# Integers of gate and up values made by GpSimd in a quantising pass

**Profile.** One profiled execution on the slowest core, in us unless ns is written; L12 is line 12 of the kernel. 1 busy time (PEld: TensorE's weight loads), 2 busy tenths in 40 slices (PEclk: granted clock), 3 DMA queues, 4 the chain that ended last, 5 costly groups with the idle time before them and its releaser, 6 DMA issues. The chain is left out here.

```text
span 2316.4 us, 24640 instructions
## 1 busy us (share of the span) xinstructions
PE 1842.8 (80%) x8481; PEld 1019.5 (44%) x8548; DVE 1463.6 (63%) x2747; ACT 846.5 (37%) x1504; POOL 291.5 (13%) x358
## 2 busy tenths in 40 slices
PE   7679998582388999858999787578848998899793
PEld 6435454241252333324455555346624554544463
DVE  5477775535857777458876373578776665499405
ACT  1245545245626666612110123311125555422320
POOL 2001112000001111220000000000003444200202
PEclk9889999796698999969999898889978999999797
DMA  6232220000016222000000100000035330000001
GB/s 209 48 76 69 67 57 16 1 0 0 10 60 164 72 69 55 1 0 0 1 1 0 52 3 0 0 1 0 1 109 97 78 88 22 1 0 0 1 0 37
DMA packets 88845, 85.01 MB, mean 37 GB/s; under 512 B 13701, under 2 KB 83859, under 8 KB 88468
## 3 DMA queue, kind: packets, MB, share of 16 engines
q1 hardware_dynamic: 87138, 79.25, 13.3%
q10 hardware_dynamic: 1586, 4.21, 0.6%
HBM read 62.44 MB, written 20.97 MB: 36 GB/s over the span
## 5 line engine op out<-in xcount | busy, mean ns | idle before, releaser
L1124 ACT ACTIVATE a_pt<-a_ps 128x512 f32<-128x512 f32 (+1 forms) x608 | 326.9, 579 | 269.8 <-PE a_ps L637 130.9
L884 DVE TENSOR_REDUCE a_nmf<-a_ps 128x2 f32<-128x1024 f32 (+2 forms) x224 | 253.9, 1145 | 93.6 <-PE a_ps L623 48.5
L620 PE MATMUL a_ps<-a_ks_,a_qs 96*128 96x512 bf16 (+3 forms) x768 | 256.5, 346 | 50.6 <-POOL a_qs L1168 11.7
L637 PE MATMUL a_ps<-a_qs,a_ks_ 128*128 128x512 bf16 (+3 forms) x712 | 230.3, 331 | 4.7 <-POOL a_qs L1168 3.3
L1928 PE MATMUL m_r_ps<-m_wq,m_r_xfb 128*128 128x512 f32 x384 | 179.3, 615 | 3.3 <-DVE m_r_prod L2265 3.3
L658 PE MATMUL a_ps<-a_pt,a_vsb 128*32 128x512 f32 (+3 forms) x1536 | 164.1, 499 | 7.2 <-POOL a_pt L1175 3.5
L637 PEld LDWEIGHTS a_ps<-a_qs,a_ks_ 128*128 128x128 bf16 x768 | 75.4, 99 | 188.2 <-ACT a_pt L1124 86.5
L1168 POOL COPY a_qs<-a_mrow 32x2048 bf16<-32x2048 bf16 x48 | 91.3, 1902 | 490.5 <-ACT a_mrow L1062 489.6
L874 DVE CUSTOM_DVE_ANT_0 a_ps<-a_ps,a_maskb 128x128 f32<-128x128 f32 (+3 forms) x256 | 119.1, 520 | 44.6 <-PE a_ps L620 34.9
L620 PEld LDWEIGHTS a_ps<-a_ks_,a_qs 96*128 96x128 bf16 x768 | 75.6, 100 | 117.4 <-DVE a_nmf L884 41.2
L2942 PE MATMUL i_s_ps<-i_s_xfb,i_wx 128*128 128x512 f32 x256 | 115.8, 595 | 0.0
(11 more groups left out here) (465 smaller groups left out, 3551.3 us busy)
## 6 DMA issues: line engine op xcount, KB each, us to landing
a_qs<-a_scratch SPq DMA_DIRECT2D x288, 64.0 KB, 2.9
a_ks_<-a_scratch SPq DMA_DIRECT2D x288, 64.0 KB, 3.0
a_scratch<-a_hib SPq DMA_DIRECT2D x48, 128.0 KB, 1.8
a_scratch<-a_midb SPq DMA_DIRECT2D x48, 128.0 KB, 1.9
a_scratch<-a_lob SPq DMA_DIRECT2D x48, 128.0 KB, 1.8
tok_x1b<-in_xT SPq DMA_DIRECT2D x2, 2048.0 KB, 9.9
m_wq<-in_m_wqkv ACTq DMA_DIRECT2D x1, 3072.0 KB
tok_x0b<-in_xT SPq DMA_DIRECT2D x4, 512.0 KB, 7.8
```

Of the source, the lines that this page charges most:

```text
L620: mm = nc.tensor.matmul(s.ps[:, bank, o:o + W], qs[x.g][0:R, j * T + t * P:j * T + (t + 1) * P], ks[x.g][0:R, j * T:j * T + W], start=True ...
L637: mm = nc.tensor.matmul(s.ps[:, bank, o:o + W], ks[x.g][:, j * T + kt * P:j * T + (kt + 1) * P], qs[x.g][:, j * T + q0:(j + 1) * T], start ...
L884: nc.vector.tensor_reduce(nm[x.par][:, first:first + n_], scores, AX.X, ALU.max).then_inc(s["mx"], 1)
L1124: nc.scalar.activation(to, copy_rows(s.ps[:, bank, 0:heads * (T - q0)], T - q0), ACT.Exp).then_inc(s["ex"], 1)
```

**Old kernel.**

- time, median of 3 runs: 2314.8 us (2312.96 to 2315.4)
- the profiled execution's own time: 2318.32 us
- its span in the profile: 2316.4 us
- TensorE busy: 1842.8 us (80%)
- VectorE busy: 1463.6 us (63%)
- ScalarE busy: 846.5 us (37%)
- GpSimd busy: 291.5 us (13%)
- mean granted TensorE clock: 0.902

**Computes.**

```python
def act_qdq(x):
    qmax = 2.0 ** (ACT_BITS - 1) - 1.0          # ACT_BITS = 16
    scale = jnp.maximum(jnp.max(jnp.abs(x)) / qmax, 1e-12)
    return jnp.clip(jnp.round(x / scale), -qmax - 1.0, qmax) * scale

def fixed_qdq_u16(x):
    scale = 1.0 / 65536.0
    return jnp.clip(jnp.round(x / scale), 0.0, 65535.0) * scale

x = act_qdq(x)
up = act_qdq(x @ lpbq_dequant(w_up).T)
gate = act_qdq(x @ lpbq_dequant(w_gate).T)
sig = fixed_qdq_u16(jax.nn.sigmoid(gate))
gate = act_qdq(gate * sig)
o = act_qdq(gate * up)
return o @ lpbq_dequant(w_down).T
```

**Modification.** Of the 12 chunks of gate integers, VectorE makes the first three and GpSimd the other nine; before, VectorE made ten and ScalarE two. All 12 chunks of up integers are made by GpSimd, written as int16 into the first half of their own chunk of U; before, VectorE made eight and ScalarE four, into a pair of buffers. GpSimd runs ahead: three gate chunks, then one gate and one up chunk in turn; it stops after nine up chunks for the all-reduce that ends the first loop, then makes the last three. The gate scale is announced to the other engines before the up scale is worked out. ScalarE computes one sigmoid of a single column at the start of the stage.

```diff
@@ -1500,46 +1500,70 @@
             W = 1024
             NW = FT * N // W
             Gi = big.enter_context(nc.sbuf_tensor("f0_Gi", [P, FT * N], I16))
-            with stage(k, "f0q", ["dve", "sc", "gi", "ga", "sig", "sq", "g2", "ua", "ua_act", "g3", "o", "m", "all"],
+            with stage(k, "f0q", ["dve", "sc", "gi", "gp", "ga", "sig", "sq", "g2", "ua", "g3", "o", "m", "all"],
                        [("sigb", 2 * W, F32), ("sqb", 2 * W, U16), ("gab", 2 * W, I16), ("mx", NW, F32),
-                        ("mo", NW, F32), ("m1", 2, F32)]) as s:
+                        ("mo", NW, F32), ("m1", 2, F32), ("warm", 1, F32)]) as s:
                 def part(v, n):
                     return v[:, n * W:(n + 1) * W]
 
-                gate_by_act, up_by_act = (5, 9), (3, 5, 7, 9)
+                def up_integers(n):
+                    return part(U, n).bitcast(I16)[:, 0:W]
+
+                by_vector = 3
 
                 @s.block.gpsimd
                 def _(pool):
                     clear_retired(k, pool)
-                    for i, m in enumerate(("maxs", "maxo")):
+                    pool.wait_ge(s["sc"], 1)
+
+                    def gate(n):
+                        nc.gpsimd.tensor_scalar(part(Gi, n), part(G, n), col["rg"], None, ALU.mult).then_inc(s["gp"], 1)
+
+                    def up(n):
+                        nc.gpsimd.tensor_scalar(up_integers(n), part(U, n), col["ru"], None, ALU.mult).then_inc(s["ua"], 1)
+
+                    for n in range(by_vector, by_vector + 3):
+                        gate(n)
+                    pool.wait_ge(s["sc"], 2)
+                    def largest(i, m):
                         pool.wait_ge(s["m"], i + 1)
                         nc.gpsimd.partition_all_reduce(col[m], s["m1"][:, i:i + 1], P, bass.bass_isa.ReduceOp.max
                                                        ).then_inc(s["all"], 1)
+
+                    for n in range(NW):
+                        if n + by_vector + 3 < NW:
+                            gate(n + by_vector + 3)
+                        if n == 9:
+                            pool.wait_ge(s["ua"], n)
+                            largest(0, "maxs")
+                        up(n)
+                    largest(1, "maxo")
 
                 @s.block.vector
                 def _(dve):
                     ch = Chain(dve, s["dve"])
                     scale(ch, "maxg", col["sx"], "sg", "rg")
+                    dve.sem_inc(s["sc"], 1)
+                    for n in range(by_vector):
+                        nc.vector.tensor_scalar(part(Gi, n), part(G, n), col["rg"], None, ALU.mult).then_inc(s["gi"], 1)
                     scale(ch, "maxu", col["sx"], "su", "ru")
                     dve.sem_inc(s["sc"], 1)
 
-                    def gate_integers(n):
-                        if n < NW and n not in gate_by_act:
-                            nc.vector.tensor_scalar(part(Gi, n), part(G, n), col["rg"], None, ALU.mult
-                                                    ).then_inc(s["gi"], 1)
-
-                    for n in range(3):
-                        gate_integers(n)
+                    def integers_made(n):
+                        if n < by_vector:
+                            dve.wait_ge(s["gi"], n + 1)
+                        else:
+                            dve.wait_ge(s["gp"], n + 1 - by_vector)
+
                     for n in range(NW):
                         sq, ga = part(s["sqb"], n % 2), part(s["gab"], n % 2)
-                        gate_integers(n + 3)
                         dve.wait_ge(s["sig"], n + 1)
                         if n >= 2:
                             dve.wait_ge(s["g2"], n - 1)
                         nc.vector.tensor_scalar(sq, part(s["sigb"], n % 2), 65536.0, 65535.0, ALU.mult, ALU.min
                                                 ).then_inc(s["sq"], 1)
                         dve.wait_ge(s["ga"], n + 1)
-                        dve.wait_ge(s["gi"], min(n + 4, NW))
+                        integers_made(n)
                         dve.wait_ge(s["sq"], n + 1)
                         nc.vector.tensor_tensor_reduce(part(G, n), ga, sq, 1.0, 0.0, ALU.mult, ALU.max,
                                                        s["mx"][:, n:n + 1]).then_inc(s["g2"], 1)
@@ -1551,14 +1575,8 @@
                     scale(ch, "maxs", col["sg"], "ss", "rs")
                     dve.sem_inc(s["sc"], 1)
                     for n in range(NW):
-                        ua, g3 = part(s["gab"], n % 2), part(s["sqb"], n % 2)
-                        if n >= 2:
-                            dve.wait_ge(s["o"], n - 1)
-                        if n in up_by_act:
-                            dve.wait_ge(s["ua_act"], up_by_act.index(n) + 1)
-                        else:
-                            nc.vector.tensor_scalar(ua, part(U, n), col["ru"], None, ALU.mult).then_inc(s["ua"], 1)
-                            dve.wait_ge(s["ua"], n + 1 - len([m for m in up_by_act if m < n]))
+                        ua, g3 = up_integers(n), part(s["sqb"], n % 2)
+                        dve.wait_ge(s["ua"], n + 1)
                         dve.wait_ge(s["g3"], n + 1)
                         nc.vector.tensor_tensor_reduce(part(G, n), g3, ua, 1.0, 0.0, ALU.mult, ALU.max,
                                                        s["mo"][:, n:n + 1]).then_inc(s["o"], 1)
@@ -1567,12 +1585,13 @@
 
                 @s.block.scalar
                 def _(act):
+                    nc.scalar.activation(s["warm"][:, :], c.eps[:, 0:1], ACT.Sigmoid)
                     act.wait_ge(s["sc"], 1)
                     for n in range(NW):
-                        if n + 3 in gate_by_act:
-                            nc.scalar.activation(part(Gi, n + 3), part(G, n + 3), ACT.Identity, scale=col["rg"]
-                                                 ).then_inc(s["gi"], 1)
-                        act.wait_ge(s["gi"], min(n + 4, NW))
+                        if n < by_vector:
+                            act.wait_ge(s["gi"], n + 1)
+                        else:
+                            act.wait_ge(s["gp"], n + 1 - by_vector)
                         if n >= 2:
                             act.wait_ge(s["sq"], n - 1)
                         nc.scalar.activation(part(s["sigb"], n % 2), part(Gi, n), ACT.Sigmoid, scale=col["sg"]
@@ -1581,16 +1600,12 @@
                             act.wait_ge(s["g2"], n - 1)
                         nc.scalar.activation(part(s["gab"], n % 2), part(G, n), ACT.Abs, scale=col["rg"]
                                              ).then_inc(s["ga"], 1)
-                    act.wait_ge(s["sc"], 2)
+                    act.wait_ge(s["sc"], 3)
                     for n in range(NW):
                         if n >= 2:
                             act.wait_ge(s["o"], n - 1)
                         nc.scalar.activation(part(s["sqb"], n % 2), part(G, n), ACT.Identity, scale=col["rs"]
                                              ).then_inc(s["g3"], 1)
-                        if n + 1 in up_by_act:
-                            act.wait_ge(s["o"], n)
-                            nc.scalar.activation(part(s["gab"], (n + 1) % 2), part(U, n + 1), ACT.Identity, scale=col["ru"]
-                                                 ).then_inc(s["ua_act"], 1)
 
             with stage(k, "f0d", ["dve", "sc", "r", "x", "sgn", "o", "y", "yd"], [("oib", 2 * FT * T, I16)]) as s:
                 oi = [copy_rows(s["oib"][:, i * FT * T:(i + 1) * FT * T], T) for i in range(2)]
```

**Outcome.** Run time went up by 0.74%.

The changed kernel takes 2330.99 us (median of 4 runs, 2328.48 to 2331.37), beside 2313.95 us (4 runs, 2312.96 to 2315.4) for the kernel before: a ratio of 1.0074, 95% interval 1.0058 to 1.009, or 17.0 us slower. The forecast was 2308 us, faster.

The account below looks back on a forecast made before the run. The prediction took VectorE and GpSimd, one at a time in SBUF, to bound the first loop, and VectorE's and ScalarE's steps with handoffs the second: about 4 us and 3 us sooner, together 7 us, 2308 us, range 2301 to 2317.

Parts of the forecast that it names:

- The cost of a chunk: Quantising pass: each GpSimd chunk takes 1.04 us, from its copy of the same size; 18 chunks make 18.7 us.
- The rival in the prediction: Quantising pass: GpSimd's scaling to int16 takes 1.6 us, 21 chunks add 12 us, about 2320 us; slower had chance 0.21.
- VectorE and GpSimd one at a time: First loop: VectorE's two operations (0.69 and 1.23 us) and GpSimd's 1.04 us chunks exclude each other and run in series.
- overlap at the handovers: First loop: about 3.5 us of the 44.6 us of serial work overlaps, leaving some 41 us.
- the first loop's sum: Loop over the gates: 23.0, 18.7 and about 2.9 us, less overlap, some 41 us; ends about 4 us sooner.
- The second loop: Loop over the products: about 1.28 us a step, 16.6 us, plus about 3 us, makes 19.6 us, 3 us sooner.
- its last term: End of the loop over the products: about 3 us for the last three GpSimd chunks.
- The earlier start: Start of the quantising pass: ScalarE's 1.28 us table load is hoisted and the first loop starts 1 us earlier.

**Why the prediction was wrong.**

The prediction was 2308 us, 7 us faster; the kernel took 2330.99 us, 17.0 us slower than before, and the quantising pass 92.8 us in place of 72.8.

**The main cause.** GpSimd's tensor_scalar on a chunk of 128 x 1024 takes 2.84 us undisturbed, not the 1.04 us of a copy. GpSimd had to bring 18 such chunks through before the first all-reduce, and that made it the engine that sets the pace: 55.4 us from its first chunk (543.59) to the end of its eighteenth (598.95), where the whole first loop had taken 45.3 us before. With the scalings replaced by copies and the loads of code (below) kept, the pass fell from 92.8 to 66.3 us and the kernel took 2306.31 us, 0.9981 of the kernel before (0.9961 to 1.0): the long chunks are 26.5 us of the pass, more than the whole loss of 20.0 us.

**The cost of a chunk, the step that failed.** The prediction took 1.04 us from a GpSimd copy of the same size and type of input. As a measure of a copy that was exact: with copies to int16 a chunk took 1.04 us where VectorE did not hold it up. But the multiplication takes 2.7 times that, with a constant as with a column of SBUF, and with an f32 output as with int16. The rival in the prediction was the right one, a slower chunk, and too small: it allowed 1.6 us, for 2320 us. The trace of before holds no GpSimd tensor_scalar of this kind, but a sign was there: GpSimd's tensor_tensor on 128 x 1024 took 2.34 us (the lines below), not 1.04.

**The loads of code, not in the sum at all.** GpSimd loads other code between an all-reduce or broadcast and a tensor_scalar or tensor_tensor. In the changed pass that happens four times, with 5.9 to 8.2 us of idle time each, and each time the trace has a pair of MODIFY_POOL_CONFIG instructions within about 1 us of its start. With the all-reduces replaced by copies the pairs and the idle times vanish and the pass falls from 92.8 to 78.1 us. In the whole time that is less sure: 2323.79 us, 11.6 above the kernel before beside it, where the change is 17.0 above, since one load of 5.7 us comes back in a later stage. The trace of before had shown such a load: in the mixture stage GpSimd stands 7.07 us, ended by nothing, between a broadcast and a tensor_tensor.

```profile
989.80 0.55 POOL L1685 PARTITION_BROADCAST a_beta<-a_beta  x1
997.42 2.33 POOL L1871 TENSOR_TENSOR a_x<-a_x,a_beta 128x1024 f32<-128x1024 f32 x1 [7.07 <-issue]
999.82 2.34 POOL L1874 TENSOR_TENSOR h<-h,a_x 128x1024 f32<-128x1024 f32 x1
```

The Trainium skill's GPSIMD Engine Reference, section 2.1 (Instruction dispatch), tells of about 6 us of loading at the first call into freshly loaded code, with no instruction visible in the profile; the 5.9 us ahead of the all-reduces agree, the 6.7 us and more ahead of the tensor_scalars are longer.

**The two causes are not independent.** Taking the loads away beside long chunks gave 14.7 us of pass (92.8 to 78.1); adding them beside short chunks cost 5.3 us (61.0 to 66.3). In the same way the long chunks are 26.5 us with the loads and 17.1 without them (78.1 against 61.0). A load costs what GpSimd cannot put into idle time. In the kernel before, a tensor_scalar of one column ahead of each of the two all-reduces forces the same loads: placed ahead of the wait for the maximum they changed nothing (ratio 1.0, interval 0.9987 to 1.0014), and placed behind it they made the pass 12.4 us longer.

**VectorE and GpSimd one at a time: right for copies, not for the chunks as they are.** The prediction counted VectorE's two operations and GpSimd's chunks in series in the first loop, less some overlap at the handovers, about 41 us from the first gate chunk. With copies it took 40.3 us (539.79 to 580.10), with a product on VectorE at 1.80 us in place of 1.23. In the changed kernel this blocking is the small part: 18 chunks of 2.84 us would be 51.1 us, and took 55.4. Adding up in series is also wrong for such chunks: 21 times 1.8 us more would put the forecast at about 2346 us, without any load, and the kernel took 2330.99 with four.

**A slip in the first loop's sum.** A loop of 41 us in place of 45.3 that starts 1 us earlier ends 5.3 us sooner; the prediction wrote about 4. With copies it ended 5.9 us sooner: 41.3 us from the first scale to the last maximum, where it had been 47.2.

**The second loop, pessimistic in its last term.** It was given 16.6 us and 3 us more for GpSimd's last chunks. With copies the way from one all-reduce to the next took 18.6 us (580.44 to 599.05) against 24.6 before, 6.0 us less, not 3; the last chunks fell into idle time but for 0.3 us on one product. So with 1.04 us chunks and no loads the change would have given more than was forecast: with copies the kernel took 2300.35 us, 11.8 less than the kernel before beside it, not 7.

**The earlier start, right.** With the table load ahead of the first wait and the gate scale announced first, ScalarE's first sigmoid began 1.9 us after VectorE's first scale instruction (535.70 to 537.55), where it had been 6.0 us. It was worth nothing here, since the sigmoid of the fourth chunk then waited for GpSimd until 547.10.

**What to carry to other kernels.**

Price a GpSimd operation by the same operation, not by one of the same shape: here the copy said 1.04 us and the multiplication took 2.84. Before GpSimd gets new work, list the kinds of its operations in order: each step between all-reduce or broadcast and tensor_scalar or tensor_tensor held GpSimd for 6 to 7 us here. That cost nothing where it stood early in idle time, all of it behind the wait for a result, and some half where GpSimd was busy throughout (14.7 us of pass for 27.0 us of idle time). Copies between them needed no load.

**What the runs showed of the hardware that was not expected.**

A long GpSimd operation holds VectorE up only for its first part. In the changed kernel, VectorE's tensor_scalar at 569.76 (0.69 us) and the product at 570.80 (1.23 us) began inside the GpSimd chunk of 568.53 to 571.37 and ran at their full speed. The operations that were held came within about 1 us of a chunk's start, or of the end of a product that had kept the chunk itself waiting (at 551.11 a tensor_scalar took 0.95 us in place of 0.69; the product ahead of it had ended at 550.54). In the second loop of that kernel, where the three chunks run one after the other from 612.14:

```profile
611.43 1.22 DVE L1581 CUSTOM_DVE_ANT_0 f_G<-f0q_sqb,f_U 128x1024 f32<-128x1024 uint16 x1
...
612.14 9.62 POOL L1523 TENSOR_SCALAR f_U<-f_U,f_sc 128x1024 int16<-128x1024 f32 x3 [6.88 <-issue]
...
612.84 1.87 DVE L1581 CUSTOM_DVE_ANT_0 f_G<-f0q_sqb,f_U 128x1024 f32<-128x1024 uint16 x1 [0.18 <-ACT f0q_sqb L1607]
...
614.64 1.22 DVE L1581 CUSTOM_DVE_ANT_0 f_G<-f0q_sqb,f_U 128x1024 f32<-128x1024 uint16 x1
```

The product at 612.84 was 0.65 us longer than 1.22, so it could run from about 613.5; the one before had ended at 612.58, when the chunk could begin to read. That is an estimate of 0.9 us of holding in a chunk of 2.84. The Trainium skill's page SBUF — State Buffer, section Who interferes with whom, says that a VectorE instruction in a two-port mode and a GpSimd one exclude each other: the one that comes first has the shared pair of ports for its whole length, and the other fully blocks; a VectorE instruction with two inputs in SBUF contends as well. The copies fit that (a tensor_scalar begun with a copy of 1.04 us took 1.56 us in place of 0.69), the long tensor_scalars do not, and the measurement decides. Why the hold ends early was not tried.
